# Expert routing with one scan and no barrier before the scatter, and local setup in two batches of loads

### What does this kernel compute?

```python
x = L0_attn_x                                     # 8 x 512 tokens, 128 channels
h = _layernorm(x) * (1 + ca) + sa
x = x + ga * _L0_attn_ref(h, ...)                 # causal attention, 16 heads
h = _layernorm(x) * (1 + cb) + sb
x = x + gb * _L0_ffn_ref(h, wg, w1, b1, w2, b2)   # 8 experts, top 1
...
x = x + ga * _L1_attn_ref(...)                    # attention without a mask
...
x = x + gb * _L1_ffn_ref(...)                     # two layers of local attention, window 64, each with its own FFN

def _top1_gate(tokens, wg, capacity):             # 4096 tokens, 8 experts, capacity 640
    gates = jax.nn.softmax(tokens @ wg)
    expert_idx = jnp.argmax(gates, axis=-1)
    mask1 = jax.nn.one_hot(expert_idx, gates.shape[-1], dtype=gates.dtype)
    pos = jnp.sum(jnp.cumsum(mask1, axis=0) * mask1, axis=-1).astype(jnp.int32) - 1
    keep = (pos < capacity).astype(gates.dtype)
    ...

def _layer(x, wqkv, qs, ksc, wo, lg, lb, w1, b1, w2, b2):
    h = shift_token(x)
    q, k, v = jnp.split(h @ wqkv, 3, axis=-1)
    q = l2norm(to_heads(q)) * qs
    k = l2norm(to_heads(k)) * ksc
    q, k = rotary_xpos(q, k)
    o = local_attention(q, k, v)
    x = x + o @ wo
    ...                                           # norm, w1, gelu gate, w2
```

### What does the change do?

In routing, the counts are copied expert by expert and scanned once over all 256 columns; a row of constants, zero where an expert begins, sets the running sum back. The sum of the exponentials and the base slot of each token are worked out while TensorE counts; the reciprocal, the gate weights and the output slots come after the input slots. The scatter moves into the same block and waits for the step that writes its indices. The first two experts' weights, loaded in that block, are issued at its start. In the local setup, the tables, the mask and the first layer's projection weights (1.73 MB of 4.08 MB) are loaded first and alone waited for; VectorE builds the first layer's tables and the mask, GpSimd the second layer's tables; TensorE waits for the rest before the first output projection.

```diff
--- before.py
+++ after.py
@@ -1346,7 +1346,7 @@
 def setup_experts(g):
     nc = g.nc
     g.wg = g.sb("wg", [P, E])
-    g.route_c = g.sb("route_c", [P, P + 3 * E])
+    g.route_c = g.sb("route_c", [P, P + 3 * E + E * NT // P])
     g.htok = g.sb("htok", [P, NT // P, C])
     g.logits = g.sb("logits", [P, NT // P, E])
     g.x_in = g.sb("x_in", [P, N])
@@ -1454,7 +1454,12 @@
     r = g.rstd[:, 0:10 * T].rearrange("p (n t) -> p n t", n=10)
     top, den, pick, pos, keep, slot = (r[:, n, :] for n in range(6))
     tri, rev = g.route_c[:, 0:P], g.route_c[:, P:P + E]
-    base, ones = g.route_c[:, P + E:P + 2 * E], g.ones_w[:, 0:T]
+    base, run = g.route_c[:, P + E:P + 2 * E], g.route_c[:, P + 3 * E:]
+    excess, entry = r[:, 6, :], r[:, 7, :]
+    totals, before = big.rearrange("p t e -> p (t e)"), ex.rearrange("p t e -> p (t e)")
+
+    def by_expert(flat):
+        return flat.rearrange("p (e t) -> p t e", e=E)
 
     def wide(col):
         return col.unsqueeze(2).broadcast_to([P, T, E])
@@ -1477,37 +1482,34 @@
             step(dve.reduce_max(top, g.logits[:, :, :], AX.X))
             step(dve.tensor_tensor(big, g.logits[:, :, :], wide(top), ALU.subtract))
             dve.wait_ge(s["sq"], 1)
-            step(dve.reduce_sum(den, ex, AX.X))
             step(dve.reduce_max(top, ex, AX.X))
-            step(dve.reciprocal(den, den))
-            step(dve.tensor_tensor(g.gate_w[:, :], top, den, ALU.mult))
-
             step(dve.tensor_tensor(big, ex, wide(top), ALU.is_equal))
             step(dve.tensor_tensor(big, big, rows(rev), ALU.mult))
             step(dve.reduce_max(pick, big, AX.X))
             step(dve.tensor_tensor(hot, big, wide(pick), ALU.is_equal))
 
+            step(dve.reduce_sum(den, ex, AX.X))
+            step(dve.tensor_tensor(cum, hot, rows(base), ALU.mult))
+            step(dve.reduce_sum(slot, cum, AX.X))
             dve.wait_ge(s["counts"], 1)
-            step(dve.tensor_copy(big, g.bank[5][:, 0:T * E].rearrange("p (t e) -> p t e", e=E)))
-            for e in range(E):
-                scan = dve.tensor_tensor_scan(ex[:, :, e], ones, big[:, :, e], 0.0, ALU.mult, ALU.add)
-                step(scan)
-            step(dve.tensor_tensor(ex, ex, big, ALU.subtract))
-            step(dve.tensor_tensor(cum, ex, g.bank[4][:, 0:T * E].rearrange("p (t e) -> p t e", e=E), ALU.add))
-            step(dve.tensor_tensor(big, cum, hot, ALU.mult))
-            step(dve.reduce_sum(pos, big, AX.X))
+            step(dve.tensor_copy(by_expert(totals), g.bank[5][:, 0:T * E].rearrange("p (t e) -> p t e", e=E)))
+            step(dve.tensor_tensor_scan(before, run, totals, 0.0, ALU.mult, ALU.add))
+            step(dve.tensor_tensor(before, before, totals, ALU.subtract))
+            step(dve.tensor_tensor(cum, by_expert(before), g.bank[4][:, 0:T * E].rearrange("p (t e) -> p t e", e=E),
+                                   ALU.add))
+            step(dve.tensor_tensor(cum, cum, hot, ALU.mult))
+            step(dve.reduce_sum(pos, cum, AX.X))
             step(dve.tensor_scalar(keep, pos, float(CAP), None, ALU.is_le))
-            step(dve.tensor_tensor(g.gate_w[:, :], g.gate_w[:, :], keep, ALU.mult))
-            step(dve.tensor_tensor(big, hot, rows(base), ALU.mult))
-            step(dve.reduce_sum(slot, big, AX.X))
             step(dve.scalar_tensor_tensor(out=slot, in0=slot, scalar=-1.0, in1=pos, op0=ALU.add, op1=ALU.add))
             step(dve.tensor_tensor(slot, slot, keep, ALU.mult))
+            step(dve.tensor_scalar(excess, keep, -float(E * CAP), float(E * CAP), ALU.mult, ALU.add))
+            step(dve.tensor_tensor(entry, slot, excess, ALU.add))
+            step(dve.tensor_copy(g.slot_in[:, :], entry))
+            g.entries = n
             step(dve.tensor_copy(g.slot_out[:, :], slot))
-
-            step(dve.tensor_scalar(keep, keep, -float(E * CAP), float(E * CAP), ALU.mult, ALU.add))
-            step(dve.tensor_tensor(slot, slot, keep, ALU.add))
-            step(dve.tensor_copy(g.slot_in[:, :], slot))
-            g.route_steps = n
+            step(dve.reciprocal(den, den))
+            step(dve.tensor_tensor(g.gate_w[:, :], top, den, ALU.mult))
+            step(dve.tensor_tensor(g.gate_w[:, :], g.gate_w[:, :], keep, ALU.mult))
 
         @block.scalar
         def _(act):
@@ -1516,14 +1518,14 @@
 
         @block.tensor
         def _(pe):
-            pe.wait_ge(s["vec"], 10)
+            pe.wait_ge(s["vec"], 7)
             flat = g.std[:, 0:T * E]
             pe.matmul(g.bank[4][:, 0:T * E], tri, flat, start=True, stop=True)
             pe.matmul(g.bank[5][:, 0:T * E], g.ones_w[:, :], flat, start=True, stop=True).then_inc(s["counts"], 1)
 
-    with nc.Block() as block:
         @block.gpsimd
         def _(pool):
+            pool.wait_ge(s["vec"], g.entries)
             for t in range(T):
                 pool.indirect_dma_start(g.slots, bass.IndirectOffsetOnAxis(ap=g.slot_in[:, t:t + 1], axis=0),
                                         g.htok[:, t, :], None, bounds_check=E * CAP - 1, oob_is_err=False)\
@@ -1802,7 +1804,7 @@
     g.xo = g.sb("l_xo", [P, N])
     g.xf = g.sb("l_xf", [P, N])
     g.ls = {n: g.sem("l_" + n) for n in (
-        "setup", "xr_loaded", "xf_loaded", "proj", "sq", "ss", "clip", "inv", "t1", "t2", "tsum", "kn",
+        "setup", "later_setup", "xr_loaded", "xf_loaded", "proj", "sq", "ss", "clip", "inv", "t1", "t2", "tsum", "kn",
         "qk_turned", "qk", "v_psum", "v", "scores", "max", "nbias", "exp", "rsum", "pnorm",
         "turned", "pt", "pv", "o", "wo", "x1", "s2", "mean", "xc", "sq2", "var", "veps", "rstd", "spread", "rstd_psum",
         "xh", "h", "gate_psum", "gate", "gelu", "value_psum", "hidden", "y2", "x2", "final", "stored")}
@@ -1812,24 +1814,27 @@
     with nc.Block() as block:
         @block.sync
         def _(sp):
-            for dst, src in ((g.lw[:, :, :], g.ins["lw"]), (g.lwo[:, :, :, :], g.ins["lwo"]),
-                             (g.lw1[:, :, :], g.ins["lw1"]), (g.lw2[:, :, :, :], g.ins["lw2"]),
-                             (g.lcol[:, :, :], g.ins["lcol"]), (g.xpos[:, :, :, :], g.ins["xpos"]),
-                             (g.lqk[:, :, :, :], g.ins["lqk"]), (g.bandf[:, :, :], g.ins["band"])):
+            for dst, src in ((g.xpos[:, :, :, :], g.ins["xpos"]), (g.lqk[:, :, :, :], g.ins["lqk"]),
+                             (g.lw[:, 0, :], g.ins["lw"][:, 0, :]), (g.bandf[:, :, :], g.ins["band"])):
                 sp.dma_start(dst, src).then_inc(s["setup"], 16)
-            sp.wait_ge(s["setup"], 8 * 16)
+            for dst, src in ((g.lwo[:, :, :, :], g.ins["lwo"]), (g.lw1[:, :, :], g.ins["lw1"]),
+                             (g.lcol[:, :, :], g.ins["lcol"]), (g.lw2[:, :, :, :], g.ins["lw2"]),
+                             (g.lw[:, 1, :], g.ins["lw"][:, 1, :])):
+                sp.dma_start(dst, src).then_inc(s["later_setup"], 16)
+
+        def tables(engine, layer):
+            for w in range(2):
+                engine.tensor_tensor(
+                    g.turn[:, layer, w, :, :, :], g.xpos[:, 2 * w:2 * w + 2, :, :],
+                    g.lqk[:, layer, 2 * w:2 * w + 2, :].unsqueeze(2).broadcast_to([P, 2, CH, HD]), ALU.mult)
 
         @block.vector
         def _(dve):
             dve.memset(g.minus_half[:, :, :], -0.5)
             dve.memset(g.graw[:, :, :], 0.0)
-            dve.wait_ge(s["setup"], 8 * 16)
+            dve.wait_ge(s["setup"], 4 * 16)
+            tables(dve, 0)
             dve.tensor_copy(g.band[:, :, :, :], g.bandf[:, :, :].unsqueeze(2).broadcast_to([P, 3, PAIRS, P]))
-            for layer in range(2):
-                for w in range(2):
-                    dve.tensor_tensor(
-                        g.turn[:, layer, w, :, :, :], g.xpos[:, 2 * w:2 * w + 2, :, :],
-                        g.lqk[:, layer, 2 * w:2 * w + 2, :].unsqueeze(2).broadcast_to([P, 2, CH, HD]), ALU.mult)
 
         @block.gpsimd
         def _(pool):
@@ -1837,6 +1842,8 @@
             pool.memset(g.vs[:, 0, :], 0.0)
             pool.memset(g.xs[:, :], 0.0)
             pool.memset(g.s2[:, :], 0.0)
+            pool.wait_ge(s["setup"], 4 * 16)
+            tables(pool, 1)
 
 
 def local_input(g, x, h_out):
@@ -2152,6 +2159,8 @@
                     if t == 3 and age:
                         value(it, 2, old)
                     values(it, t, layer_of(it, new), t + 3 if ahead else CH)
+                    if t == 0 and age == 1:
+                        pe.wait_ge(s["later_setup"], 5 * 16)
                     if t == 0 and age:
                         project_out(it, old)
                     if not last or t < 3:
@@ -2560,7 +2569,8 @@
     rope = np.stack([heads_to_partitions(np.tile(t, (H, 1)).T).T for t in (c8, s8)], 1).astype(np.float32)
     tri = (i[:, None] <= i[None, :]).astype(np.float32)
     e = np.arange(E, dtype=np.float32)
-    route_c = np.concatenate([tri, np.tile(np.concatenate([E - e, e * CAP, np.ones(E)]), (P, 1))], 1)
+    run = np.tile((np.arange(NT // P) > 0).astype(np.float32), E)
```

(1 more changed line is left out.)

### What does the profiler show before the change?

The page is one execution under the profiler, slowest core; times in us unless marked ns, Lnnn a source line. Parts: engine busy times, 40 slices in busy tenths (PEclk is TensorE's granted clock), DMA queues, the critical chain, the costliest instruction groups (busy, mean ns, idle before and its releaser), DMA issues. The chain is left out here.

```text
span 2206.3 us, 41497 instructions
## 1 busy us (share of the span) xinstructions
PE 1799.6 (82%) x13060; PEld 939.0 (43%) x13060; DVE 1409.2 (64%) x2467; ACT 1162.2 (53%) x2814; POOL 928.2 (42%) x1035
## 2 busy tenths in 40 slices
PE   4798888887167357999999996389999999999996
PEld 2344444435156223333333222245555555555552
DVE  5566667654211345776777782468888788888872
ACT  0265555560033014766666673067777677776771
POOL 3255455441411421122222111267667677666760
PEclk9599999896589557998999997699999999999996
DMA  2122222223133311222222222311111111111210
GB/s 70 50 83 87 79 82 86 78 75 102 52 93 87 112 54 51 87 86 77 76 87 90 86 75 78 115 33 30 44 37 34 37 38 50 41 39 41 53 42 17
DMA packets 98742, 145.42 MB, mean 66 GB/s; under 512 B 13528, under 2 KB 51611, under 8 KB 98456
## 3 DMA queue, kind: packets, MB, share of 16 engines
q1 hardware_dynamic: 96536, 139.33, 20.2%
q0 software_dynamic: 2048, 4.16, 0.7%
HBM read 78.74 MB, written 49.28 MB: 58 GB/s over the span
## 5 line engine op out<-in xcount | busy, mean ns | idle before, releaser
L1230 DVE TENSOR_REDUCE M_sb<-banks 128x1 f32<-128x512 f32 (+3 forms) x1024 | 549.0, 581 | 293.3 <-PE banks L831 147.8
L1026 ACT ACTIVATE probs_sb<-banks 128x512 f32<-128x512 f32 (+3 forms) x1024 | 473.4, 516 | 324.5 <-PE banks L866 319.2
L831 PE MATMUL banks<-K_sb,Q_sb 72*128 72x512 bf16 (+3 forms) x1024 | 375.7, 372 | 48.4 <-issue 20.8
L866 PE MATMUL banks<-Q_sb,K_sb 75*128 75x512 bf16 (+3 forms) x1024 | 359.8, 358 | 37.4 <-DMA Q_sb<-mrows_sb 31.2
L882 PE MATMUL banks<-probs_sb,V_sb 128*32 128x512 f32 (+3 forms) x2048 | 250.2, 555 | 6.4 <-POOL probs_sb L1119 5.2
L831 PEld LDWEIGHTS banks<-K_sb,Q_sb 72*128 72x128 bf16 x1024 | 105.1, 103 | 316.1 <-DVE M_sb L1230 164.8
L2201 ACT ACTIVATE l_p_sb<-banks,l_nb_sb,l_inv_sb 128x128 f32<-128x128 f32 x512 | 228.1, 465 | 10.7 <-DVE l_nb_sb L2373 9.9
L2287 POOL TENSOR_TENSOR l_pn_sb<-l_p_sb,l_rs_sb 128x512 f32<-128x512 f32 x128 | 150.1, 1172 | 144.2 <-DVE l_rs_sb L2379 142.7
L2279 POOL TENSOR_TENSOR l_inv_sb<-l_clip_sb,l_minus_half_sb 128x16 f32<-128x16 f32 x64 | 186.2, 2910 | 56.0 <-DVE l_clip_sb L2348 54.1
L2272 POOL TENSOR_TENSOR l_ts_sb<-l_t_sb 128x1024 f32<-128x1024 f32 x64 | 153.2, 2394 | 42.4 <-DVE l_t_sb L2327 25.6
L866 PEld LDWEIGHTS banks<-Q_sb,K_sb 75*128 75x128 bf16 x1024 | 102.9, 101 | 136.3 <-ACT probs_sb L1026 32.3
(11 more groups left out here) (258 smaller groups left out, 3426.1 us busy)
## 6 DMA issues: line engine op xcount, KB each, us to landing
Q_sb<-qk_dram SPq DMA_DIRECT2D x192, 96.0 KB
o_dram<-osum_sb SPq DMA_DIRECT2D x64, 256.0 KB, 2.6
l_vs_sb<-l_vt_sb SPq DMA_DIRECT2D x112, 128.0 KB, 2.3
qk_dram<-parts_sb SPq DMA_DIRECT2D x96, 128.0 KB
K_sb<-qk_dram SPq DMA_DIRECT2D x32, 288.0 KB
spack_sb<-o_dram SPq DMA_DIRECT2D x16, 256.0 KB, 3.6
opack_sb<-o_dram SPq DMA_DIRECT2D x16, 256.0 KB, 3.7
x<-xnew_sb SPq DMA_DIRECT2D x16, 256.0 KB, 5.5
```

The source lines that it names most:

```text
L831: mm = pe.matmul(out[:, 0:width], g.Q[0:RK, par, q, h, k * P:(k + 1) * P], g.K[0:RK, par, qk(q), hk(h), 0:width], start=True, stop=not causal)
L866: pe.matmul(SB[ring % 3][:, t0:N], g.K[0:RM, slot, qk(q), hk(h), k * P:(k + 1) * P], g.Q[0:RM, slot, q, h, t0:N], start=True, stop=True).t ...
L1026: act.activation(g.probs[:, k, h, t0:N], SB[ring % 3][:, t0:N], ACT.Exp, scale=scale)\
L1230: dve.reduce_max(g.M[:, u % 2, k, h:h + 1], SA[ring % 3][:, 0:width], AX.X, negate=True)\
```

### What were the times without the change?

| what | value |
|---|---|
| device time, median of 3 runs | 2208.63 us (2202.42 to 2208.76) |
| the profiled execution's own time | 2208.01 us |
| its span | 2206.3 us |
| granted TensorE clock, mean of the span | 0.882 |
| busy: TensorE matmul, VectorE, ScalarE, GpSimd | 82%, 64%, 53%, 42% |
| last of 32 scatters issued (0.97 us long) | at 613.49 us |
| first expert matmul starts | at 621.86 us |
| last DMA issue of the local setup (bandf, 192 KB, 9.5 us to landing) | at 1400.92 us |
| first matmul of the local layers starts | at 1417.44 us |

### Did it help?

The edit hardly moved the run time (-0.39%).

| | before | changed |
|---|---|---|
| device time, median of 20 runs each | 2208.70 us | 2200.03 us |
| lowest to highest | 2194.11 to 2215.66 us | 2189.23 to 2207.58 us |
| ratio to the kernel before, 95% interval | | 0.9961 (0.9945 to 0.9978) |
| the profiled execution's own time, its span | 2208.01, 2206.3 us | 2203.20, 2201.2 us |
| first routing step to first scatter, in the trace | 15.40 us | 11.53 us |

By the ratio the gain is 8.6 us, between 4.9 and 12.1. Single runs of one kernel spread over 20 us, so the total has to be read from many runs and the two stretches from the trace.

What follows compares the result with a forecast made beforehand. Routing and local setup were taken as serial stretches with TensorE idle, whose savings come off the end: 2208.6 - 4.8 (routing) - 7.0 (setup) = 2197 us, 8 times in 10 between 2190 and 2204.

Steps and rivals of the forecast that it cites:

- The setup's loads: Local setup: with 42% of the bytes ahead, the awaited loads land at about 1404 us, loads having started at 1397.21.
- The tables: Local setup: VectorE needs 1.75 us for the mask and half of 2.48 for its tables, with GpSimd working beside it.
- The inputs behind the weights: Local setup: inputs asked for at about 1407.5 us queue behind other weights; first matmul near 1410.5, not 1417.44: 7 us.
- Routing's steps: Routing, VectorE's chain: 1.37 us into the counts' wait, 1.05 behind the indices, 1.4 by one scan, one short step: about 4.0.
- one short step less: Routing, VectorE's path to the scatter: one short step fewer, such a step over 32 elements taking about 0.22 us.
- The single scan: Routing: eight scans of 226 ns become one over 256 elements, 0.7 us against 2.1, 1.4 less.
- The barrier: Routing, between the indices' end and the first scatter: of 1.4 us the barrier's part, about 0.8, goes.
- The clock: TensorE, later stages: strongest way to a slower kernel, one more stretch at granted clock 0.53 returns 13 us, about 2210 us.

Runs made afterwards that it cites:

- second comparison: The changed kernel as it is, timed again against the kernel before, beside the padded kernel: 2198.62 against 2210.41 us, ratio 0.9938 (0.9914 to 0.9962).

### Why was the prediction right, and which terms were mis-sized?

The change speeds up routing and local setup, both stretches in which TensorE has next to nothing to do (2.1 us of matmuls in routing, none in the setup). The prediction said that routing would lose 4.8 us and the setup 7.0, that both would reach the end whole, and that the kernel would take 2197 us, between 2190 and 2204. It took 2200.03 us, and in a second comparison 2198.62.

The main cause of the gain is the idle time taken out of those two stretches: from 15.40 to 11.53 us in routing and from 20.23 to 13.79 us in the setup, 10.3 us together. With the same code but both stretches made long again (15.4 and 20.9 us) the kernel took 2209.17 us against 2210.41 for the kernel before, ratio 1.0001; the changed kernel beside it took 2198.62 us. That the saving reaches the end was right: putting the two stretches back to their length cost 11.5 us in the mean (standard error 2.9) for 11.2 us of stretch, and the new routing and the new setup alone were each faster beyond their intervals, 0.9967 and 0.9953. That the totals came within about 3 us of the forecast is in part luck, as the two comparisons of the same kernels gave 8.6 and 13.7 us.

- *The setup's loads, right in size, in part by luck.* The prediction put the awaited loads at 6.8 us after the first issue, naming their 42% of the bytes; they came at 6.7. But 42% of the 13.2 us that all loads had taken is 5.6, and it gave no source for the other 1.2. In two other kernels the same loads came at 8.2 and 8.4 us. This is where the setup's gain lies: with all loads awaited, in the new order, the stretch took 20.1 us again.
- *The tables, wrong in mechanism.* The prediction had GpSimd build its half beside VectorE at no cost to it, and gave VectorE 3.0 us for the mask and its own half. They took 4.02 us; without GpSimd's tables they took 2.96, and with all four tables on VectorE 4.16. So halving VectorE's share saved 0.14 us, not 1.24. The trace shows how: VectorE's two tables took 0.69 and 1.75 us where four in a row had taken 0.62 each, and GpSimd's took 1.71 and 1.77. The lengths fit engines that take turns: GpSimd's first, started 0.04 us after VectorE's first, ended at 1408.06 us, and VectorE's second at 1408.67, 0.61 us later, which is what one takes alone. All four were ready 3.5 us after the first had started, where VectorE alone builds four in 2.5. The Trainium skill, page "SBUF — State Buffer", section "SBUF: two separate sides", says that GpSimd and VectorE share a pair of ports under an exclusive lock, so that a GpSimd operation that reads SBUF and a VectorE operation with two SBUF inputs block each other while either runs. The trace agrees: VectorE's second table, with two inputs in SBUF, took 1.75 us and not 0.62 beside GpSimd's, and the mask, a copy with one input, took 1.74 us beside GpSimd and 1.75 without it.
- *The inputs behind the weights, right in size.* They were to be asked for 10.3 us after the first load and the first matmul to start at 13.3; it was 11.0 and 13.8. The prediction had the inputs queue behind the other weights. These were still landing at 390 GB/s for 0.8 us after the request, and that cost little: from request to matmul it took 2.8 us, against 3.0 in the prediction and 2.6 before the change. The inputs were asked for late because VectorE ran late.
- *Routing's steps, 4.0 predicted and 3.43 measured.* Two terms failed. The prediction counted "one short step less" for 0.2 us; there is none, as the count of short steps ahead of the indices falls only by those already named. And it priced the two steps that reorder between tokens and experts like the others; they took 0.59 us each and not 0.42, together 0.34 us. The single scan, estimated at 0.7 us, took 0.69.
- *The barrier, 0.8 predicted and 0.44 measured.* From the indices to the first scatter it took 1.41 us with the barrier and 0.97 without. The prediction's 0.8 had no row to rest on. The 0.97 us that stay do not come from VectorE's trailing steps, although the profile names one of those as what the scatter waited for: with them moved behind all scatters it was the same 0.97 us. What they are is open.
- *The clock, right in the likely case.* The strongest case against was one more 40 us stretch of busy TensorE at half the clock, for 2210 us. The mean total of lower-clock time did not grow: in the second comparison it fell from 523 to 513 us. That is about the idle time removed, as both stretches lie at a granted clock of 0.50 to 0.52, the 1.2 GHz level, though such a fall has a standard error of 6 us. The Trainium skill, page "TensorE: Matmul & The Clock Gate", section "What's actually happening", says that an idle TensorE is clocked at 1.2 GHz; here the trace agrees with it. The noise goes with the clock: runs of one kernel spread over some 20 us, by 0.30 to 0.42 us for each us at the lower clock. One profiled execution of the changed kernel spent 829 us on work that took 824 in the profile of before, so that pair showed half of the gain.

So the sum was 11.8 us where the stretches gave 10.3: 0.9 too much in routing and 0.6 in the setup.

### What carries over to other kernels?

Where all engines wait at a stage's edge, list what the first work behind it needs and wait for that alone; here the 42% of the bytes that were asked for first had landed after 6.7 us, when all took 13.2. The share of the bytes alone gives 5.6, so take it as the least that the wait can be; 6.7 to 8.4 us were measured. Splitting two-input elementwise work between VectorE and GpSimd does not halve its time (four tables were ready after 3.5 us split and 2.5 us on VectorE alone), so price such a split as taking turns. When runs of one kernel spread by 1%, take a small gain from the stretch in the trace and test with a padded kernel, the new code with the old waits, whether it reaches the end.

### What did the runs show of the hardware that was not expected?

- VectorE's scan took 226 ns for 32 columns, each read with a stride of 8, and 692 ns for 256 columns in order, an eighth of which is 87 ns.
- A VectorE step on 256 elements that reads PSUM and reads or writes its SBUF side with a stride of 32 elements took 0.59 us against 0.42 with neighbours in order.
- The awaited loads landed 6.7 to 7.0 us after their first issue in four profiles in which GpSimd built tables, and 8.2 and 8.4 us in the two in which it built none. The tables are built only after these loads have landed, so building them cannot have sped the loads up; the cause is open, and with two runs it may be chance. It is why the kernel without the second layer's tables and the one with all tables on VectorE had longer setup stretches (14.4 and 15.5 us) than the changed kernel.
